# Five middle graphs as a hardware loop instead of five written-out copies, on every engine

### Which function is being tuned?

```python
def _gat(h, adj, W, a, out_features):
    Wh = jnp.matmul(h, W)
    e = jnp.matmul(Wh, a[:out_features]) + jnp.swapaxes(jnp.matmul(Wh, a[out_features:]), 1, 2)
    e = jax.nn.leaky_relu(e, negative_slope=0.2)
    att = jax.nn.softmax(jnp.where(adj > 0, e, NEG), axis=1)
    return jnp.matmul(att, Wh)

# L0, for each graph
h = _gat(x, adj, W1, a1, F); h = _gat(h, adj, W2, a2, F)
h = _layernorm(x + h, g_ln1, b_ln1)
x = _layernorm(h + relu(h @ w_ff1 + b_ff1) @ w_ff2 + b_ff2, g_ln2, b_ln2)

# L1, 8 heads of 16, 4 relations
attn = softmax(q @ k.T / sqrt(16))
out = sum(attn * (adj == r) @ v_r for r in range(4))
x = _ln(x + out @ Wo + bo, g1, beta1)
y = _ln(x + gelu(x @ W1 + b1) @ W2 + b2, g2, beta2)
```

### What was edited?

On each of the five engines the Python loop over the five middle graphs becomes a hardware loop. The body is the same call. Its graph number `c` is now a register and not a number, so the counts of the waits in the body, and the DRAM addresses of the transfers that depend on the graph, are made from a register. `is_graph` is false for a register; no order of work is altered.

```diff
@@ sync
-            for c in range(B - 3):
+            with sp.Fori(0, B - 3) as c:
                 main((c, 1), True, True, True)
@@ gpsimd
-            for c in range(B - 3):
+            with pool.Fori(0, B - 3) as c:
                 main((c, 1), True, True, True)
@@ scalar
-            for c in range(B - 3):
+            with act.Fori(0, B - 3) as c:
                 main((c, 1), True, True, True)
@@ vector
-            for c in range(B - 3):
+            with dve.Fori(0, B - 3) as c:
                 main((c, 1), True, True, True)
@@ tensor
-            for c in range(B - 3):
+            with pe.Fori(0, B - 3) as c:
                 main((c, 1), True, True, True)
```

### What did one profiled run look like?

How to read it: one execution, slowest core, us unless ns; L and a number is a source line. 1 busy time by engine, 2 the same in 40 slices (tenths; PEclk the granted TensorE clock), 3 DMA queues, 4 the chain that set the end, 5 groups by cost and what they waited for, 6 DMA issues and landing times.

```text
span 2272.6 us, 24415 instructions
## 1 busy us (share of the span) xinstructions
PE 1953.1 (86%) x9176; PEld 768.7 (34%) x9176; DVE 1750.0 (77%) x2088; ACT 1109.4 (49%) x1521; POOL 413.9 (18%) x159
## 2 busy tenths in 40 slices
PE   3666889998889988899898988899888998988997
PEld 1323323253224432244222542235322442243233
DVE  6565887978878879777879788787897778788761
ACT  2343445544654446635456345554466354633652
POOL 0001800054000620035100550006300130022000
PEclk8888879998899979999799988999799997998887
DMA  3015402052022310232010420223102210231000
GB/s 119 31 53 83 130 1 31 8 122 65 1 38 47 102 39 1 38 85 92 10 25 13 112 74 1 38 42 98 48 1 38 47 47 10 38 56 47 1 1 9
DMA packets 37711, 104.80 MB, mean 46 GB/s; under 512 B 5904, under 2 KB 6288, under 8 KB 37456
## 3 DMA queue, kind: packets, MB, share of 16 engines
q1 hardware_dynamic: 37584, 103.12, 19.6%
HBM read 73.35 MB, written 4.19 MB: 34 GB/s over the span
## 4 chain that ended last, share of the span: by engine, by line
issue 59%; PE 14%; POOL 12%; DMA 7%; DVE 5%; ACT 1%; SPq 0%; POOLq 0%; DVEq 0%; ACTq 0%
POOL NM L522 8%; DMA AN<-in_adjT 6%; PE pv L1301 5%; POOL M L515 3%; PE st L1293 3%; DVE MX L1005 2%; PE ms L1229 1%; POOL PT L489 1%; DMA AM<-in_adjT 1%; PE st L1264 1%; DVE LP L879 1%; PE ms L1116 1%; DVE LP L888 1%; PE ms L1124 0%; PE ms L1209 0%
## 5 line engine op out<-in xcount | busy, mean ns | idle before, releaser
L1030 DVE TENSOR_TENSOR PM<-PT,M 128x1024 f32<-128x1024 f32 x512 | 602.4, 1220 | 214.0 <-ACT PT L746 213.9
L1005 DVE TENSOR_REDUCE MX<-st 128x1 f32<-128x1024 f32 x512 | 608.8, 1218 | 131.5 <-PE st L1264 129.6
L746 ACT ACTIVATE PT<-st 128x1024 f32<-128x1024 f32 x512 | 495.8, 1020 | 228.1 <-PE st L1293 228.0
L1264 PE MATMUL st<-KS,QS 96*128 96x512 bf16 x1024 | 356.4, 452 | 102.8 <-DVE MX L1005 51.9
L489 POOL TENSOR_TENSOR PT<-PT,POW 128x8 f32<-128x8 f32 x32 | 59.0, 1842 | 1645.1 <-DVE PT L803 1645.1
L1301 PE MATMUL pv<-PM,VV 128*32 128x512 f32 x2048 | 271.0, 601 | 58.0 <-DVE PM L1030 58.0
L1293 PE MATMUL st<-QS,KS 99*128 99x512 bf16 x1024 | 291.6, 407 | 28.5 <-issue 19.3
L1229 PE MATMUL ms<-LP,WHS 128*128 128x512 f32 x512 | 253.9, 622 | 61.4 <-DVE WHS L898 61.4
L1301 PE MATMUL pv<-PT,VV 128*32 128x512 f32 x2048 | 276.0, 611 | 0.0
L654 ACT ACTIVATE LP<-LP,LMIN 128x1024 f32<-128x1024 f32 x128 | 147.0, 1149 | 184.0 <-DVE LMIN L888 184.0
L1264 PEld LDWEIGHTS st<-KS,QS 96*128 96x128 bf16 x1024 | 93.9, 108 | 345.0 <-DVE MX L1005 181.0
(11 more groups left out here) (146 smaller groups left out, 1788.2 us busy)
## 6 DMA issues: line engine op xcount, KB each, us to landing
AN<-in_adjT SPq DMA_DIRECT2D x64, 512.0 KB, 3.5
AM<-in_adjT SPq DMA_DIRECT2D x64, 512.0 KB, 3.5
QS<-QP SPq DMA_DIRECT2D x96, 128.0 KB, 5.5
KS<-QP SPq DMA_DIRECT2D x96, 128.0 KB, 6.4
XT<-in_xT SPq DMA_DIRECT2D x8, 512.0 KB, 3.5
out_T<-PM SPq DMA_DIRECT2D x8, 512.0 KB, 2.6
MAT<-in_mats SPq DMA_DIRECT2D x1, 1280.0 KB, 5.6
QS<-CR SPq DMA_DIRECT2D x48, 8.0 KB
```

The source lines that it names most:

```text
L746: nc.scalar.activation(PT[:, n % 3, 2 * pr:2 * pr + 2, :], st[pr][:, :, :], ACT.Exp).then_inc(sems["p_ready"], 1)
L1005: nc.vector.reduce_max(MX[:, g, t, h:h + 1], st[tick % 2][:, :, :].rearrange("p a n -> p (a n)"), AX.X).then_inc(sems["mx_read"], 1)
L1030: nc.vector.tensor_tensor(PM[:, n % 2, 2 * pr:2 * pr + 2, :], PT[:, n % 3, 2 * pr:2 * pr + 2, :], M1[:, t:t + 1, hs(it)].to_broadcast([P, ...
L1264: ins = nc.tensor.matmul(st[tick % 2][:, half, :], QS[0:KROWS, h, t * P:(t + 1) * P], KS[0:KROWS, h, hs(half)], start=True, stop=True)
```

### How long did it take before?

| | before |
|---|---|
| time, median of 3 runs | 2275.86 us (2274.36 to 2276.95) |
| profiled execution, its own time | 2274.36 us |
| span of the profile | 2272.6 us, 24415 instructions |
| PE busy | 1953.1 us (86%), 9176 matmuls |
| PE weight loads busy | 768.7 us (34%) |
| DVE busy | 1750.0 us (77%), 2088 instructions |
| ACT busy | 1109.4 us (49%), 1521 instructions |
| POOL busy | 413.9 us (18%), 159 instructions |

### Faster or slower?

The edit cost 1.4% of the run time.

The changed kernel took 2309.89 us (median of 4 runs, 2306.96 to 2312.36), against 2276.4 us for the kernel before in the same comparison: 1.0145 times as long, 95% interval 1.0125 to 1.0166, or 33 us more.

A forecast was written before the change was run, and what follows sets the result against it. The prediction took TensorE and VectorE to share the limit in the looped part. It added 75 us of register arithmetic to 2276 us, nothing for jumps or code fetch, giving about 2350 us, range 2278 to 2470 us.

The forecast's parts named there:

- Slower, with no work removed: Whole kernel: the change removes no computation and adds register arithmetic; slower by over 0.2% given chance 0.80.
- Register arithmetic in front of nearly every wait costs 75 us: TensorE's waits, about 310 per graph at 0.1 us: 31 us, half showing, so 15 us per graph, 75 over five.
- arithmetic that only hides: All waits: if the added arithmetic only hides, time stays at 2278 us; within 0.2% given chance 0.12.
- Shows in VectorE's short chained instructions: Graph attention steps: arithmetic shows in VectorE's chained instructions about 0.2 us apart, and where TensorE's groups follow one another.
- Five jumps back cost nothing to 10 us: Loop ends: each jump at most a flag branch's 2.37 us, overlapping between engines; nothing to 10 us.
- Code is fetched once more or less either way: Code fetch, whole kernel: about the same with or without the loop; no wait in the rows put down to it.
- a shorter program that spares TensorE's stalls: TensorE issue stalls spared, arithmetic nearly all ahead of blocked engines: about 2265 us; faster by over 0.2% given 0.08.

### Why the change cost 33 us and not the 74 us forecast

The main cause of the loss: at the end of each of the first four trips of the loop TensorE's sequencer stood in its loop branch for 4.8 to 5.3 us, on the path, since no other engine had work that could go on. Four boundaries between graphs (from the last mask product of one to the first maximum of the next) grew from 6.5 to about 12.3 us, 23 us in all. TensorE came back at the lower clock, and the score stages behind the boundaries (the ticks, in which VectorE takes the maxima) were 2 to 4 us longer each, of which 1 to 2.5 us were left at the first mask product. Three runs carry this. With register counts but no jumps on TensorE, VectorE and ScalarE the loss was 7 us. With one jump in place of four it was 11 us. With an added wait of about 5 us on TensorE in the kernel before, and no loop at all, it was 28 us.

**"Slower, with no work removed" was right.** Busy times of VectorE, ScalarE and GpSimd moved by at most 2 us.

**"Register arithmetic in front of nearly every wait costs 75 us" was wrong, and it was the whole sum.** The forecast took 0.1 us for a wait, 310 waits, half of it on the path: 15 us a graph. The count was fair (348 register instructions a graph on TensorE, 290 on VectorE), and so was the price: a wait got one fused instruction, with a record of 37 ns on TensorE and 46 ns on VectorE, and four in a row on VectorE started 0.1 us apart. The share on the path was wrong: 5 graphs with register counts and no such jumps cost 7 us, 1.4 us a graph and so about a twentieth of the 31 us, not half. The first graph of the loop, which has all the arithmetic and no jump ahead of it, was 0.5 us longer up to the end of its attention stage. The trace shows the register instruction for the next wait start while the engine is still in the instruction before, so most of the arithmetic falls into that time. The forecast named this case, arithmetic that only hides, at 2278 us and gave it little chance; the arithmetic alone came to 2285 us.

**"Shows in VectorE's short chained instructions" was wrong.** Four chained instructions inside the loop start 0.21 to 0.23 us apart, as they did in the written-out code. The instruction that makes the next count starts 0.01 to 0.02 us after the one in front of it, so the count is ready before the wait is.

**"Five jumps back cost nothing to 10 us" was the step that failed in kind.** There are four jumps, not five. The sum had them at nothing; they were priced from the 2.37 us that TensorE idles around a read of a flag and an If. But that branch goes a short way ahead (its own record is about 0.2 us), and a loop's branch goes back over a whole trip. They were also expected to overlap among the engines and so to hide. They do overlap, but at this boundary all three big engines jump at once, so the longest of them is the wait: with TensorE's loop written out again VectorE's jump still held the boundary up by 3 us, and the kernel took 2295 us. With the loop on TensorE alone it took 2303 us.

**"Code is fetched once more or less either way" missed what a jump does to the fetch.** The two fetch queues moved somewhat more (1.51 for 1.28 MB and 0.66 for 0.40 MB), and at another time. Each of TensorE's four long branches had two 16 KB fetches on one of the two queues; they began within 1.1 us of the branch and took 1.4 to 2.7 us. Around one such boundary of the kernel before (1251 to 1258.6 us) nothing was fetched. A fetch alone does not hold the branch: one began with the fifth branch, which fell through in 76 ns. The other side that the forecast named, a shorter program that spares TensorE's stalls, did not show either: TensorE's "issue" waits ahead of a graph's score tiles grew from 16.6 to 39.5 us. GpSimd and SyncE, with 60 and 128 records in a trip, went on 0.2 to 0.3 us after their branch; VectorE, ScalarE and TensorE, with 592, 407 and 1515, needed 3 to 8 us. ScalarE's 5.8 to 7.8 us are not all the jump's, as its next instruction came 4.1 us late where the branch fell through too. The Trainium skill, page "Runtime: NRT & Kernel Launch", section "Instruction fetch mechanics", says that each engine prefetches its code in order into a small buffer, and that a taken branch to code outside it must wait for a fetch. The trace agrees: the stalled branches have fetches in them, and only those that go back over a long trip stall. That the stall is the fetch was not isolated by a run, and no run put a short trip on a big engine. The run that moved two 512 KB transfers away from the jump shortened TensorE's branch from 5.05 to 4.22 us (medians).

**The clock was not in the forecast.** TensorE's first groups behind the pause took 1.88 us and not 1.02, at a granted clock of 0.50 and not 1.00, and the score stage of one graph ran at 0.85 and not 0.89. This came back with the added wait alone (1.89 us). The Trainium skill, page "TensorE: Matmul & The Clock Gate", section "What's actually happening", says that an idle TensorE falls to 1.2 GHz; by that rule a TensorE pause of 5 us costs more than 5 us, and the trace agrees: with the added wait, 5.6 us of boundary and about 2 us behind it. The forecast could have seen it: in the kernel before, the group of four matmuls behind the 2.37 us around the flag read, from which the jumps were priced, took 1.87 us, and such a group takes 1.04 us elsewhere.

The two errors pull in opposite directions: the arithmetic was taken ten times too high (75 against 7 us), and the jumps were left out of the sum, though they are worth most of the 33 us (33 less 7, about 26 us). "Slower" was right for the wrong reason. How much of the longer attention stages and of the last two graphs' score stages (3.4 us in one of them, which has neither jump nor register) is the clock's own pattern from run to run stays open. Open too is why the gap between a graph's last maximum and its first mask product shrank from 2.5 to 1.3 us; it did so in the kernel with register counts and no such jumps as well, and not with the loop on TensorE alone.

### What carries over to other kernels?

Price a hardware loop by its jumps, not by its counters: ask where the branch back stands, whether any engine has queued work to cover it, and how long a trip is. Two graphs to a trip cost 11 us and not 33, and loops on the two short programs alone left the boundaries between graphs as they were (6.4 to 6.6 us). Arithmetic for the next wait is nearly free where each engine instruction takes longer than it; and a pause of TensorE has to be priced with the slow stretch that follows it.

### What did the runs show of the hardware?

- A loop branch that goes back over a long body takes 4.8 to 5.3 us on TensorE (3.65 to 5.3 us with the loop there alone), 76 ns where it falls through. The record of the branch shows this on TensorE only; on VectorE (3.0 to 4.4 us, 1.0 us where it falls through) and ScalarE (5.8 to 7.8 us, 4.1 us where it falls through) it is a gap behind a record of about 50 ns. VectorE's waits name it "issue" only with TensorE's loop written out; with all engines in the loop they name TensorE.
- A wait against a register has one sequencer instruction ahead of it, with a record of 37 ns (TensorE, ScalarE) or 46 ns (VectorE); on VectorE four in a row started 0.1 us apart. Some four thousand more sequencer instructions in the program moved the time by 0.35%.
- After about 8 us without a matmul TensorE's next groups of four took 1.88 and 1.91 us. After a short pause both were seen in the kernel before: 1.02 us behind 2.31 us, and 1.87 us behind 2.37 us at another place.
